# Transposes of the next tile's convolved rows moved to the end of the tile, into the bank of the diagonal products

### Which function is being tuned?

```python
def _layernorm(x, axis=-1, eps=1e-05):
    m = jnp.mean(x, axis=axis, keepdims=True)
    v = jnp.var(x, axis=axis, keepdims=True)
    return (x - m) / jnp.sqrt(v + eps)

# x (2, 512, 512); mixer: 128 heads of 64, 8 groups, state 128, 4 conv taps, chunks of 128
def _L0_attn_ref(x, norm_w, in_proj_w, conv_w, conv_b, dt_bias, A_log, Dp, gnorm_w, out_proj_w):
    residual = x
    h = x * jax.lax.rsqrt(jnp.mean(x * x, axis=-1, keepdims=True) + EPS) * norm_w
    proj = jnp.einsum('bsd,od->bso', h, in_proj_w)
    gate = proj[..., :D_INNER]
    hBC = proj[..., D_INNER:D_INNER + CONV_DIM]
    dt = proj[..., D_INNER + CONV_DIM:]
    hBC = jax.nn.silu(causal_conv(hBC, conv_w, conv_b))
    hid = hBC[..., :D_INNER].reshape(b, s, H_M, P_M)
    B = hBC[..., D_INNER:D_INNER + G_M * N_M].reshape(b, s, G_M, N_M)
    C = hBC[..., D_INNER + G_M * N_M:].reshape(b, s, G_M, N_M)
    dt = jax.nn.softplus(dt + dt_bias)
    A = -jnp.exp(A_log)
    D_res = Dp[None, None, :, None] * hid
    hid_dt = hid * dt[..., None]
...
    A_cs = jnp.cumsum(Ac, axis=-1)
    L = jnp.exp(segsum(Ac))
    M = jnp.einsum('bcihn,bcjhn->bcijh', Ch, Bh) * jnp.transpose(L, (0, 2, 3, 4, 1))
    Y_diag = jnp.einsum('bcijh,bcjhp->bcihp', M, hc)
    decay_states = jnp.exp(A_cs[..., -1:] - A_cs)
    states = jnp.einsum('bclhn,bhcl,bclhp->bchpn', Bh, decay_states, hc)
...
    prev_states = jnp.einsum('bhij,bjhpn->bihpn', decay_chunk, states_cat)[:, :-1]
    Y_off = jnp.einsum('bclhn,bchpn,bhcl->bclhp', Ch, prev_states, jnp.exp(A_cs))
    y = (Y_diag + Y_off).reshape(b, S, H_M, P_M)[:, :s] + D_res
    y = y.reshape(b, s, D_INNER)
    yg = y * jax.nn.silu(gate)
    ygr = yg.reshape(b, s, G_M, gsz)
    ygr = ygr * jax.lax.rsqrt(jnp.mean(ygr * ygr, axis=-1, keepdims=True) + EPS)
    y = ygr.reshape(b, s, D_INNER) * gnorm_w
    out = jnp.einsum('bsd,od->bso', y, out_proj_w)
    return residual + out

x = x + 0.5 * _L0_ffn_ref(_layernorm(x, axis=-1), ...)   # a small mixture of 8 rank-16 experts
x = x + _L0_attn_ref(_layernorm(x, axis=-1), ...)
x = x + 0.5 * _L0_ffn_ref(_layernorm(x, axis=-1), ...)
```

### What was edited?

The transposes of a tile's convolved rows go to the psD half of their sequence and no longer to psX. For the first tile of a group they stay where they were, behind the projection of the next tile's rows for b = 0. For the seven other tiles of a group they are issued at the end of the tile before, behind the off-diagonal products. So psD is filled twice in a tile and psX twice (before once and three times), and the counts that the other engines wait for are changed to match. A transposed half goes into psD once VectorE has added the diagonal products of that half to yg.

```diff
--- before.py
+++ after.py
@@ -198,10 +198,10 @@
         t_full, t_free = o_full, o_free
         l_full, l_free = family("tail")
 
-        PT = {"R": (0, 0), "P": (2, 2), "X": (3, 3), "D": (1, 1)}
+        PT = {"R": (0, 0), "P": (2, 2), "X": (2, 2), "D": (2, 2)}
         PL = {"R": (0, 0), "P": (2, 2), "X": (2, 1), "D": (4, 4)}
 
-        Y0, XD0, YS0 = 4, 1, 1
+        Y0, XD0, YS0, LD0 = 4, 1, 1, 1
 
 
         x_in = [sem(f"x_in{i}") for i in range(4)]; nw_in = sem("norm_w_in"); tab_in = sem("tables_in")
@@ -388,7 +388,7 @@
             def tile(t, s, g, first, end, last):
                 if first:
 
-                    sp.wait_ge(t_full["X"][0], BASE["X"][0] + 3 * t + 1)
+                    sp.wait_ge(t_full["D"][0], BASE["D"][0] + 2 * t + 1)
                 else:
                     sp.wait_ge(wo_hi, t)
                 apart(sp)
@@ -569,13 +569,13 @@
 
                     pe.wait_ge(t_free[b][i], BASE[b][i] + PT[b][i] * t + k)
 
-                def hid_tok(b):
-                    pe.wait_ge(hid_ok, 2 * t + b + 1)
-                    fill("X", b, 0)
+                def hid_tok(u, b):
+                    pe.wait_ge(hid_ok, 2 * u + b + 1)
+                    pe.wait_ge(t_free["D"][b], BASE["D"][b] + PT["D"][b] * u)
                     for c in range(NCH):
                         k = (b * NCH + c) * P
-                        mm = pe.transpose(psX[:, b, c * P:(c + 1) * P], hidT[:, k:k + P], ident[:])
-                    mm.then_inc(t_full["X"][b], 1)
+                        mm = pe.transpose(psD[:, b, c * P:(c + 1) * P], hidT[:, k:k + P], ident[:])
+                    mm.then_inc(t_full["D"][b], 1)
 
                 def hid_next(b):
                     if b == 0:
@@ -593,7 +593,7 @@
 
                 def chunk_states(b):
                     pe.wait_ge(xd_ok, XD0 + 2 * t + b + 1)
-                    fill("X", b, 1)
+                    fill("X", b, 0)
                     for c in range(NCH - 1):
                         mm = pe.matmul(psX[:, b, c * P:(c + 1) * P], BTok[:, b * NCH + c], XD[:, b, c],
                                        start=True, stop=True)
@@ -601,8 +601,10 @@
 
                 if not last:
                     hid_next(0)
-                hid_tok(0)
-                hid_tok(1)
+                if first:
+                    for b in range(NB):
+                        pe.wait_ge(l_free["D"][b], LD0 + 4 * g)
+                        hid_tok(t, b)
                 if not last:
                     hid_next(1)
                 if last:
@@ -615,7 +617,7 @@
                 for b in range(NB):
 
 
-                    fill("D", b, 0)
+                    fill("D", b, 1)
                     for h in range(2):
                         pe.wait_ge(m_ok[h], 2 * t + b + 1)
                     for c in range(NCH):
@@ -625,12 +627,15 @@
                                            LM[:, h, b, c], start=True, stop=True)
                     mm.then_inc(t_full["D"][b], 1)
                 for b in range(NB):
-                    fill("X", b, 2)
+                    fill("X", b, 1)
                     for c in range(NCH - 1):
                         k = (b * NCH + c + 1) * P
                         mm = pe.matmul(psX[:, b, c * P:(c + 1) * P], ST[:, b, c], CT[:, k:k + P],
                                        start=True, stop=True)
                     mm.then_inc(t_full["X"][b], 1)
+                if not end and not last:
+                    hid_tok(t + 1, 0)
+                    hid_tok(t + 1, 1)
 
             def mixture(step):
 
@@ -672,7 +677,7 @@
                         if m < 2:
                             ended("D", m)
                         else:
-                            pe.wait_ge(l_free["D"][m % 2], 4 * g + m // 2)
+                            pe.wait_ge(l_free["D"][m % 2], LD0 + 4 * g + m // 2)
                     if m == 0:
                         pe.wait_ge(wo_lo, TPG * g + 4 * (hf + 1))
                     u = turn(m, hf, last)
@@ -940,7 +945,7 @@
                 def tap_next(b):
                     if not last:
                         act.wait_ge(dh_ok, t + 1)
-                        act.wait_ge(t_full["X"][b], BASE["X"][b] + 3 * t + 1)
+                        act.wait_ge(t_full["D"][b], BASE["D"][b] + 2 * t + 1)
                         act.wait_ge(t_full["P"][b], BASE["P"][b] + 2 * t + 1)
                         tap(hidT[:, b * S:(b + 1) * S], psP[:, b], t + 1, True).then_inc(tap_ok, 1)
 
@@ -1044,7 +1049,7 @@
 
                 if not last:
 
-                    act.wait_ge(t_full["D"][1], BASE["D"][1] + TPG * (g + 1))
+                    act.wait_ge(t_full["D"][1], BASE["D"][1] + 2 * TPG * (g + 1))
                     for q in range(2):
                         act.wait_ge((rawb_in, rawc_in)[q], 16 * (g + 2))
                         apart(act)
@@ -1064,7 +1069,7 @@
                     taps(0, 1)
                 share_hi(g, 1, 1, last)
                 if not last:
-                    act.wait_ge(t_full["X"][1], BASE["X"][1] + 3 * TPG * (g + 1))
+                    act.wait_ge(t_full["X"][1], BASE["X"][1] + 2 * TPG * (g + 1))
                     taps(1, 0)
                     taps(1, 1)
                 if not last:
@@ -1082,7 +1087,7 @@
             y4 = YG[:, bass.ds(s, 1), :].rearrange("p a (b c i) -> p (a b) c i", b=NB, c=NCH)
             for b in range(NB):
                 e.wait_ge(t_free["X"][b], BASE["X"][b] + PT["X"][b] * (t + 1))
-                e.wait_ge(t_free["D"][b], BASE["D"][b] + t + 1)
+                e.wait_ge(t_free["D"][b], BASE["D"][b] + 2 * t + 2)
             apart(e)
             e.tensor_tensor(y4[:, :, 1:NCH], y4[:, :, 1:NCH], E[:, :, 1:NCH], ALU.add).then_inc(y_step, 1)
 
@@ -1250,6 +1255,8 @@
                 conv(conv_st, 2 * b, hidT[:, b * S:(b + 1) * S], bank(f"h{b}"), 0, free_sem(f"h{b}"))
 
             dve.memset(mx[:], 0.0).then_inc(ys_ok, 1)
+            for i in range(2):
+                dve.memset(sm[:, i:i + 1], 0.0).then_inc(l_free["D"][i], LD0)
             dve.memset(dtS[6][:], 1.0).then_inc(conv_ready, 1)
             dve.wait_ge(conv_ready, 1)
             dve.memset(dtS[6][:, 0::P], 0.0).then_inc(conv_ready, 1)
@@ -1375,12 +1382,11 @@
                 by_head = lambda a: a.rearrange("p c (h q) -> p c h q", h=2)
                 dve.wait_ge(xd_ok, XD0 + 2 * t)
                 for b in range(NB):
-                    dve.wait_ge(t_full["D"][b], BASE["D"][b] + t)
-                    dve.wait_ge(t_full["X"][b], BASE["X"][b] + 3 * t + 1)
+                    dve.wait_ge(t_full["D"][b], BASE["D"][b] + 2 * t + 1)
                     ch = slice(b * NCH, (b + 1) * NCH)
-                    dve.tensor_tensor(by_head(HC[:, ch]), by_head(psX[:, b].rearrange("p (c i) -> p c i", c=NCH)),
+                    dve.tensor_tensor(by_head(HC[:, ch]), by_head(psD[:, b].rearrange("p (c i) -> p c i", c=NCH)),
                                       dtk[:, ch, bass.ds(2 * t, 2)].unsqueeze(3).to_broadcast([P, NCH, 2, HP]),
-                                      ALU.mult).then_inc(t_free["X"][b], 1)
+                                      ALU.mult).then_inc(t_free["D"][b], 1)
                 conv_next(0)
                 dve.wait_ge(cb_ok, 2 * (g + 1))
                 conv_next(1)
@@ -1389,7 +1395,7 @@
 
 
                 for b in range(NB):
-                    dve.wait_ge(t_full["X"][b], BASE["X"][b] + 3 * t + 2)
+                    dve.wait_ge(t_full["X"][b], BASE["X"][b] + 2 * t + 1)
                 dve.tensor_copy(ST[:, :, 0], psX[:, :, 0:P]).then_inc(st_step, 1)
                 dve.wait_ge(last_in, 16)
                 for c in range(1, NCH - 1):
@@ -1419,11 +1425,11 @@
                     share_lo(g, 1, 0, last)
                 dve.wait_ge(dh_ok, t + 1)
                 for b in range(NB):
-                    dve.wait_ge(t_full["D"][b], BASE["D"][b] + t + 1)
+                    dve.wait_ge(t_full["D"][b], BASE["D"][b] + 2 * t + 2)
                     y = YG[:, bass.ds(s, 1), b * S:(b + 1) * S].rearrange("p a t -> p (a t)")
                     dve.tensor_tensor(y, y, psD[:, b], ALU.add).then_inc(t_free["D"][b], 1)
                 for b in range(NB):
-                    dve.wait_ge(t_full["X"][b], BASE["X"][b] + 3 * t + 3)
+                    dve.wait_ge(t_full["X"][b], BASE["X"][b] + 2 * t + 2)
                     dve.wait_ge(e_ok, t + 1)
                     dve.tensor_tensor(E[:, b, 1:NCH], E[:, b, 1:NCH],
                                       psX[:, b, 0:(NCH - 1) * P].rearrange("p (c i) -> p c i", c=NCH - 1), ALU.mult
@@ -1483,7 +1489,7 @@
                                              op0=ALU.mult, op1=ALU.add).then_inc(l_free["D"][m % 2], 1)
 
                 def added(m):
-                    dve.wait_ge(l_free["D"][m % 2], 4 * g + m // 2 + 1)
+                    dve.wait_ge(l_free["D"][m % 2], LD0 + 4 * g + m // 2 + 1)
 
                 if not last:
                     for q in range(2):
@@ -1596,7 +1602,7 @@
 
                     pool.wait_ge(bc_ok, 4 * (g + 1))
```

(6 more changed lines are left out.)

### What does the profiler show before the change?

How to read it: one execution, slowest core, us unless ns; L and a number is a source line. 1 busy time by engine, 2 the same in 40 slices (tenths; PEclk the granted TensorE clock), 3 DMA queues, 4 the chain that set the end, 5 groups by cost and what they waited for, 6 DMA issues and landing times.

```text
span 1664.9 us, 36243 instructions
## 1 busy us (share of the span) xinstructions
PE 1608.0 (97%) x9728; PEld 1349.4 (81%) x9728; DVE 1219.7 (73%) x2337; ACT 1111.4 (67%) x2165; POOL 848.7 (51%) x560
## 2 busy tenths in 40 slices
PE   5799999999999999999999999999999999999988
PEld 4678888888788887888888887888878888888876
DVE  5878873888658875688748886588856887488865
ACT  3778853888348872788538883488726885388833
POOL 2037760677307772377505774077723775157730
PEclk9989999999999999999999999999999999999999
DMA  3144320444024430344104440143302442043301
GB/s 115 38 137 151 117 61 13 150 137 132 10 62 150 119 111 13 102 137 131 60 13 145 126 142 16 61 151 117 114 13 93 137 131 68 13 146 117 120 13 52
DMA packets 72714, 155.33 MB, mean 93 GB/s; under 512 B 9424, under 2 KB 25936, under 8 KB 72656
## 3 DMA queue, kind: packets, MB, share of 16 engines
q1 hardware_dynamic: 72656, 154.75, 29.5%
HBM read 152.09 MB, written 2.62 MB: 93 GB/s over the span
## 4 chain that ended last, share of the span: by engine, by line
PE 82%; DVE 8%; ACT 3%; issue 3%; POOL 2%; DMA 1%; DVEq 0%; SPq 0%; POOLq 0%; ACTq 0%
PE psP L449 42%; PE psD L684 17%; PE psD L624 6%; PE psX L631 5%; PE psX L598 4%; PE psX L577 3%; DVE yg_split L1355 2%; POOL yg L1087 1%; POOL yg L1096 1%; DVE C_T L1217 1%; DVE hidT L1217 1%; DVE scores L1371 1%; PE psX L703 1%; PE psR L457 1%; PE psP L471 1%
## 5 line engine op out<-in xcount | busy, mean ns | idle before, releaser
L684 PE MATMUL psD<-wo_hi,yg_split 128*128 128x512 f32 x1024 | 328.4, 394 | 17.1 <-DVE yg_split L1355 11.6
L449 PE MATMUL psP<-hT_hi,wt_hid 128*128 128x512 f32 x1008 | 344.8, 403 | 0.0
L449 PE MATMUL psP<-hT_hi,wt_gate 128*128 128x512 f32 x1024 | 333.0, 396 | 2.0 <-DVE hidT L1217 2.0
L953 ACT ACTIVATE scores<-scores,neg_cs_tok 128x128 f32<-128x128 f32 x1024 | 319.2, 390 | 0.8
L1217 DVE SCALAR_TENSOR_TENSOR hidT<-psP,conv_w,hidT 128x511 f32<-128x511 f32 x378 | 282.3, 748 | 35.0 <-ACT hidT L752 5.4
L1612 POOL TENSOR_TENSOR hid_dt_decay<-hid_dt,decay_tok 128x384 f32<-128x384 f32 x128 | 104.0, 833 | 322.4 <-DVE hid_dt L1381 283.5
L929 ACT ACTIVATE yg_split<-yg 128x512 fp32r<-128x512 f32 x128 | 80.4, 629 | 280.1 <-PE psD L684 220.1
L1590 POOL TENSOR_SCALAR_AFFINE_SELECT scores<-cs_rows 128x1024 f32<-128x1024 f32 x128 | 147.1, 1171 | 230.0 <-PE psD L624 207.2
L684 PEld LDWEIGHTS psD<-wo_hi,yg_split 128*128 128x128 f32 x1024 | 192.2, 188 | 64.2 <-DVE yg_split L1355 16.3
L449 PEld LDWEIGHTS psP<-hT_hi,wt_gate 128*128 128x128 f32 x1024 | 193.3, 189 | 40.7 <-DVE hidT L1217 2.2
L449 PEld LDWEIGHTS psP<-hT_hi,wt_hid 128*128 128x128 f32 x1008 | 189.5, 188 | 37.3
(11 more groups left out here) (176 smaller groups left out, 2812.8 us busy)
## 6 DMA issues: line engine op xcount, KB each, us to landing
cs_rows<-running_sums SPq DMA_DIRECT2D x128, 512.0 KB, 5.2
decay_rows<-running_sums SPq DMA_DIRECT2D x128, 192.0 KB, 3.3
raw_hid<-in_in_proj_t SPq DMA_DIRECT2D x66, 256.0 KB, 2.6
raw_gate<-in_in_proj_t SPq DMA_DIRECT2D x64, 256.0 KB, 5.4
wo_raw<-in_out_proj_t SPq DMA_DIRECT2D x64, 256.0 KB, 2.9
residual<-in_x SPq DMA_DIRECT2D x4, 512.0 KB, 5.2
raw_b<-in_in_proj_t SPq DMA_DIRECT2D x8, 256.0 KB, 2.6
raw_c<-in_in_proj_t SPq DMA_DIRECT2D x8, 256.0 KB, 2.8
```

The costliest lines, as they stand in the source:

```text
L449: last = pe.matmul(dst, w, h[:, a, cols], start=(n == 0), stop=(n == 3 * KD - 1))
L684: mm = pe.matmul(psD[:, m % 2], y, w[:, kt], start=(hf == 0 and n == 0), stop=(hf == 1 and n == 11))
L953: last_i = act.activation(LM[:, h, b, c], LM[:, h, b, c], ACT.Exp, bias=nct[:, k, bass.ds(2 * t + h, 1)])
```

### How fast was the old version?

| | |
|---|---|
| median of 3 runs | 1667.34 us (1666.51 to 1667.4) |
| the profiled execution, its own time | 1666.77 us |
| its span in the profile | 1664.9 us |
| TensorE (PE) busy | 1608.0 us, 97% of the span |
| VectorE (DVE) busy | 1219.7 us, 73% |
| ScalarE (ACT) busy | 1111.4 us, 67% |
| GpSimd (POOL) busy | 848.7 us, 51% |
| mean granted TensorE clock | 0.993 of full speed |

### Faster or slower?

The kernel now needs 1.6% more time.

The changed kernel took 1692.37 us (median of 5 runs, 1688.42 to 1693.88) against 1666.51 us for the kernel before (5 runs): 1.0155 times as long, 95% interval 1.0138 to 1.0171. The profiled execution took 1688.42 us, its span is 1686.5 us against 1664.9 us. The medians differ by 25.9 us and the spans of the two traces by 21.6 us: the profiled execution was the quickest of the five, at a granted clock of 0.995 of full speed, and the other four had 0.990 to 0.992. No trace shows where those 4 us lie.

What follows compares the result with a forecast made beforehand. TensorE was taken to bound the tiles; the new wait's loop of 16.70 us against 16.63 loses the saved entry and adds 0.07 us in 56 tiles, 4 us, so 1671 us, range 1662 to 1680.

Steps and rivals of the forecast that it cites:

- TensorE bounds the tiles: On TensorE: one tile's transposes to the next take 16.63 us without a gap; nothing else matters unless TensorE must wait.
- psD would come just in time for the first half of the transposes and 0.14 us late for the second: At a tile's end: VectorE's adds free psD at about 727.16 for b = 0; b = 1 is 0.14 us late.
- the wait closes a loop through the convolution's first tap: From tap through VectorE's adds, transposes and projection back to the tap: 16.70 us a tile against 16.63.
- its longer part: The loop's stretch from the tap that waits for the b = 1 projection to the end of VectorE's adds: 10.40 us.
- TensorE's part of the loop: From adds to tap: half the transposes 0.4, b = 0 projection 2.85, then 3.92 less 0.79 and 0.08 us.
- a pause at the wait: On TensorE: the pipeline of weight loads also drains at the wait, 0.1 us a tile more, giving 1677 us.
- the likeliest case: Whole kernel: the saved entry is lost and 0.07 us a tile more, 4 us over 56 tiles, giving 1671 us.
- one entry into the projections is saved: On TensorE: with both projections back to back one switch of matmul kinds falls away, 0.08 us a tile, 4.5 us.
- The strongest way to the other side: VectorE, fed earlier, reaches its adds 0.15 us sooner, the wait vanishes and the saved entries stand: 1663 us.
- the rival for the tiles: In the bank-alone experiment: filling psD twice a tile itself costs, so time stays near 1690 us; no chance given.

### Why the time rose by 26 us where 4 us were expected

The main cause: moved to the end of a tile, TensorE's transposes of the next tile's rows need a PSUM tensor (psD) that VectorE frees only at that moment, with its adds of the diagonal products. TensorE waits there for VectorE, VectorE waits further on for TensorE's projections, and this closed loop set the tile at 16.97 us where TensorE's own work had set it at 16.63 us. The wait also laid bare the jump of TensorE's loop over the tiles, 0.2 us that had been hidden behind queued matmuls. With the adds put ahead of one other operation in VectorE's order (the one that makes wo_lo, 0.67 us), and nothing moved on TensorE, a tile takes 16.57 us and the kernel 1670.97 us instead of 1692.37 us. A second cause, 6.5 us, is in no tile of the loop: VectorE's wait behind the jump back to the top of the group loop grew from 2.3 to 3.4 us, and sixteen empty instructions ahead of the loop took that back (1685.91 us). Of the 25.9 us between the medians the traces show 21.6 us; the other 4 us are the difference between the profiled execution of the changed kernel and its median, and no run explains them.

Point by point:

- **That TensorE bounds the tiles before the change, and that no work is removed: right.** TensorE's tile was 16.63 us without a gap, and its matmuls are the same in number (9728).
- **That psD would come just in time for the first half of the transposes and 0.14 us late for the second: near.** In the changed kernel the second add ends 719.04 - 718.59 = 0.45 us after the transposes start, whose first half needs 0.4 us: 0.05 us late, and 0.16 us until the load of weights starts. The first half didn't wait: from the start of the off-diagonal products to the transposes it is 1.45 us here, and 1.44 us with the adds put ahead.
- **That the wait closes a loop through the convolution's first tap (on ScalarE): right, and its longer part as well.** From the tap for b = 1 (725.60) to the end of the adds (736.00) it is 10.40 us, as in the kernel before. One operation of 0.60 us put ahead of the adds made every tile 0.60 us longer, to 17.57 us, although VectorE has 2 us of idle time a tile. That idle time stands ahead of the convolution for b = 0, where VectorE waits for the tap for b = 0, and this tap too needs a projection that runs behind the held transposes. The convolution for b = 1 starts at 726.41, 0.03 us after its tap ended and directly behind the one for b = 0: the two ways round the loop are almost equally long, and no run separates them.
- **The step that failed: TensorE's part of the loop, put at 6.30 us, is 6.56 us** (725.60 - 719.04). The prediction added durations: half of the transposes 0.40, two projections 5.62, 0.28 to the tap. The trace has 0.11 us from the end of the add to the first weight load, then 0.60 us instead of 0.40 us to the next projection (with a gap of 0.18 us before the projection's weight load), then 5.57 and 0.28 us. What fills that gap is the jump of TensorE's tile loop: TensorE's sequencer waits for the second add until 719.13, takes the jump from 719.29 to 719.50, and is through with the registers at 719.70. At the end of a group's first tile, where the same hold is followed by no jump, the next load comes after 0.39 us; at the loop's last pass, where the jump isn't taken and lasts 0.08 us, after 0.47 us; with the adds put ahead the jump is there, no hold is, and there is no gap either. So the tile went to 10.40 + 6.56 = 16.96 us, not to 16.70 us: 0.33 us over the kernel before instead of 0.07 us. Over the run the steps between the tiles of a group lost 16.5 us where 4 us were expected. The prediction did price a pause at the wait, at 0.1 us a tile and 1677 us, but left it out of the likeliest case, and it named another mechanism, a pipeline of weight loads that drains; the load after 0.39 us in the first tiles speaks against that one. The two delays together were 0.11 + 0.20 = 0.31 us, of which the projections, 0.05 us shorter than put, took a little back.
- **That one entry into the projections is saved, 0.08 us a tile: near.** Back to back the two projections take 5.57 us instead of 5.70 us, 0.13 us less, but from the off-diagonal products to the transposes it is 1.44 us where it had been 1.36 us to the projection. The net is what the kernel with the adds ahead shows, 16.57 us against 16.63 us.
- **The strongest way to the other side, that VectorE reaches its adds sooner, the wait vanishes and the time is 1663 us: the condition didn't come about, and once a further edit brought it about the size was near.** With the adds put ahead so that the wait is gone, and VectorE's code shifted as well, the kernel took 1664.66 us, 0.9984 times the kernel before (0.9975 to 0.9994). By itself VectorE got its transposed rows earlier, but then it waits for the tap (120.0 us of such waits in the run against 5.4 us before), as the prediction had said.
- **What the prediction didn't see: the jump back of VectorE's group loop.** The change takes wait instructions out of VectorE's tiles and puts two instructions ahead of the loop. In the gap behind the jump the profile's instruction queue moved one block of 8,192 bytes before and two after; with the sixteen empty instructions it is one again, and the wait 2.3 us. In all eight kernels that were profiled the long wait (3.33 to 3.63 us) goes with two blocks and the short one (2.20 to 2.57 us) with one. So the place of VectorE's code decides the wait; that is shown. In the first tile of a group VectorE's operations are on the path, so the 1.1 us were paid six times. A page of the Trainium skill bears on the mechanism: by "Runtime: NRT & Kernel Launch", section "Instruction fetch mechanics", a taken branch to code that isn't in the engine's small instruction memory must first fetch it by DMA. The trace agrees with this by the blocks in the gap; the trace's queue doesn't tell which engine a block was for, so that the second block is VectorE's is argued from its time.

That the bank itself costs was the rival for the tiles. With the transposes in the new bank at their old place a tile took 16.63 us and the kernel 1677.03 us, so it doesn't cost in the tiles; the long wait at the six jumps was there too.

### What carries over to other kernels?

Before work of the bounding engine is moved next to a buffer's release, follow the loop that the new wait closes all the way round and add a delay for each hand-over (here 0.11 us). Look as well at what the engine's sequencer does right behind the wait: a loop's jump that queued work used to cover (0.2 us here) is then paid in every pass. Idle time of the other engine ahead of the place where it waits for the first one is no slack. The cheap remedy lay in the other engine's order, the operation that frees the buffer ahead of one that TensorE doesn't wait for in that tile (21.4 us here). The Trainium skill, "Perfetto Trace Analysis", section "Optimization Strategy", advises to make the dependency behind a gap start or complete sooner; here that gave the 21.4 us. With both remedies the kernel is 0.16% faster than the kernel before, so the change as a whole was worth little even then. And compare the first operation behind every loop's jump in both traces, since a change of a few instructions can move it by a microsecond.

### What did the runs show of the hardware?

- Sixteen empty instructions ahead of a loop made the kernel 6.5 us faster: the wait behind the jump back was 3.33 to 3.60 us without them and 2.24 to 2.57 us with them. One instruction more in each tile's code had the same effect (2.2 to 2.4 us).
- TensorE, when held up for 0.16 us between its two halves of transposes, lost 1.16 - 0.80 = 0.36 us. Behind the hold its sequencer took the loop's jump (0.21 us) and the register work, and the projection's weight load came 0.60 us after the one that had been held; in the first tile of a group, with the same hold and no jump, it came after 0.39 us. With no hold the jump took the same 0.21 us and cost nothing.
